# Order of loads and row turns at the entry of a mixture-of-experts stage

### What is the reference?

```python
# x: (8, 512, 256); E, K = 8, 2; DM, DE = 256, 704
y = _rmsnorm(x, rms_w)                                  # of _layernorm(x)
logits = jnp.einsum('bsd,ed->bse', y, gate_w)
vals, idx = jax.lax.top_k(logits, K)
w = jax.nn.softmax(vals, axis=-1)
w_full = jnp.einsum('bsk,bske->bse', w, jax.nn.one_hot(idx, E, dtype=x.dtype))
up = jnp.einsum('bsd,end->bsen', y, W1)
gate = jnp.einsum('bsd,end->bsen', y, W2)
h = jax.nn.silu(up) * gate
out = jnp.einsum('bsen,emn->bsem', h, W3)
comb = jnp.einsum('bsem,bse->bsm', out, w_full)
return x + comb
...
x = x + jnp.tanh(g_xattn[3]) * _L3_xattn_ref(_layernorm(x, axis=-1), ctx_1024, ctx_1024, ...)
x = x + jnp.tanh(g_ffn[3]) * _L3_ffn_ref(_layernorm(x, axis=-1), ...)
```

### What does the change do?

SyncE waits for the third early row tile before it loads the first two experts. ScalarE issues the first three row loads ahead of the residual of the sixth batch instead of behind it. In the early part of the block, the copy of the fifth row tile stands ahead of the seventh batch's residual; the loads of the first two regular tiles stand ahead of the fifth tile's silu, and the copy of the first regular tile ahead of the eighth batch's residual. TensorE turns the first regular tile ahead of the fourth early tile's output matmuls, without a wait of its own for the table.

```diff
@@ recips_sync
     if s.late_loads:
         busiest_expert_sync(sp, e, s.next)
+        sp.wait_ge(s.next.row_loaded_s[2], 16)
         for dst, src in s.next.loads:
             sp.dma_start(dst, src).then_inc(s.next.weights_loaded, 16)
@@ xattn_act, in the turns
         if route:
             ratios(n - 3)
             copy_ranks(n - 3)
+            if n == B:
+                for j in range(3):
+                    moe_load(act, e, s.next, j)
             residual(n - 3)
@@ moe_early_pe
         for part in range(3):
             moe_widen(pe, e, s, j, part)
-        if j + 1 < EARLY:
-            moe_turn_rows(pe, e, s, j + 1)
+        moe_turn_rows(pe, e, s, j + 1)
         moe_narrow(pe, e, s, j - 1)
 
 
 def moe_pe(pe, e, s):
     pe.wait_ge(s.sems["tiles_ready"], 1)
-    moe_turn_rows(pe, e, s, EARLY)
     for j in range(EARLY, MOE_TILES):
@@ moe_early_act
-    for j in range(3):
-        moe_load(act, e, s, j)
     moe_copy_row(act, e, s, 0)
     moe_silu(act, e, s, 0, 0)
...
     for part in range(2):
         moe_silu(act, e, s, 3, part)
+    moe_copy_row(act, e, s, 4)
     residual(B - 2)
-    moe_copy_row(act, e, s, 4)
     moe_result(act, e, s, 2)
-    for part in range(2):
-        moe_silu(act, e, s, 4, part)
-    residual(B - 1)
-
-
-def moe_act(act, order, e, s):
     act.wait_ge(s.sems["tiles_ready"], 1)
     for j in range(EARLY, EARLY + 2):
         moe_load(act, e, s, j)
+    for part in range(2):
+        moe_silu(act, e, s, 4, part)
     moe_copy_row(act, e, s, EARLY)
     moe_result(act, e, s, EARLY - 2)
+    residual(B - 1)
+
+
+def moe_act(act, order, e, s):
     for j in range(EARLY, MOE_TILES):
```

### What does the profiler show before the change?

How to read it: one execution, slowest core, us unless ns; L and a number is a source line. 1 busy time by engine, 2 the same in 40 slices (tenths; PEclk the granted TensorE clock), 3 DMA queues, 4 the chain that set the end, 5 groups by cost and what they waited for, 6 DMA issues and landing times.

```text
span 2426.0 us, 42355 instructions
## 1 busy us (share of the span) xinstructions
PE 2279.2 (94%) x16202; PEld 1661.9 (69%) x16202; DVE 1339.3 (55%) x3005; ACT 968.2 (40%) x2308; POOL 630.3 (26%) x555
## 2 busy tenths in 40 slices
PE   6987999999999998998999999988988999999998
PEld 4554677776666665554666765544656899999997
DVE  6775654774555556676466533348774444444442
ACT  2476555454444443343233322125664322222222
POOL 3454222262001002211232200015464322222222
PEclk8999999999999999999999999998997999999999
DMA  6124102121001000121001029600243732222221
GB/s 217 56 96 141 36 18 71 36 97 44 27 28 52 27 27 27 58 76 34 1 1 37 1 83 328 211 0 14 69 145 138 254 79 36 34 35 36 36 36 27
DMA packets 85271, 167.85 MB, mean 69 GB/s; under 512 B 12976, under 2 KB 65968, under 8 KB 82488
## 3 DMA queue, kind: packets, MB, share of 16 engines
q1 hardware_dynamic: 47928, 115.95, 14.3%
q0 software_dynamic: 16368, 26.23, 5.5%
q10 hardware_dynamic: 20784, 23.06, 3.1%
HBM read 120.43 MB, written 77.45 MB: 82 GB/s over the span
## 4 chain that ended last, share of the span: by engine, by line
PE 86%; DVE 8%; issue 2%; ACT 2%; DMA 2%; POOL 0%; SPq 0%; ACTq 0%; DVEq 0%; POOLq 0%
PE PS L2563 15%; PE PS L2610 7%; PE PS L3174 5%; PE PS L3186 5%; PE PS L1684 5%; PE PS L1702 4%; PE PS L3243 3%; PE PS L3208 3%; PE PS L2210 3%; PE PS L700 3%; PE PS L782 3%; PE PS L2238 3%; PE PS L3234 3%; PE PS L3269 3%; DVE mem L1250 3%; PE PS L3279 2%
## 5 line engine op out<-in xcount | busy, mean ns | idle before, releaser
L2563 PEld LDWEIGHTS PS<-ctx2T,x_all 128*128 128x128 f32 x2904 | 336.2, 193 | 4.2 <-issue 1.0
L2563 PE MATMUL PS<-ctx2T,x_all 128*128 128x128 f32 x2904 | 336.6, 276 | 0.8 <-issue 0.8
L2906 POOL DMA_INDIRECT out_x<-xnT,moe_small x71 | 128.5, 1810 | 395.7 <-ACT xnT L2718 340.2
L2610 PE MATMUL PS<-mem,moe_small 128*128 (+1 forms) x852 | 196.0, 380 | 1.3 <-ACT xnT L2718 0.8
L2610 PEld LDWEIGHTS PS<-mem,moe_small 128*128 128x128 f32 x852 | 156.6, 191 | 20.0 <-issue 1.9
L2879 DVE COPY x_all<-mem 128x2816 f32 x66 | 107.6, 1631 | 89.7 <-issue 88.4
L1250 DVE TENSOR_REDUCE mem<-PS 128x32 f32<-128x2048 f32 x48 | 109.9, 2290 | 85.2 <-PE PS L725 85.2
L3704 POOL TENSOR_TENSOR mem<-mem,moe_small 128x512 f32<-128x512 f32 x64 | 82.2, 1304 | 206.3 <-DVE moe_small L3569 206.3
L3559 DVE TENSOR_REDUCE moe_small<-PS 128x2 f32<-128x1024 f32 x64 | 78.4, 1226 | 101.4 <-PE PS L3234 101.4
L3384 ACT ACTIVATE mem<-PS,moe_small 128x128 f32<-128x128 f32 x256 | 89.8, 377 | 93.2 <-DVE moe_small L3554 93.2
L1702 PE MATMUL PS<-mem 128*128 128x256 f32 x512 | 118.7, 386 | 5.6 <-DVE x_all L1834 4.7
(11 more groups left out here) (418 smaller groups left out, 4611.3 us busy)
## 6 DMA issues: line engine op xcount, KB each, us to landing
slots<-in_trash_rows SPq DMA_DIRECT2D x8, 4290.0 KB, 63.4
mem<-in_L_ffn_experts SPq DMA_DIRECT2D x9, 2176.0 KB, 14.4
mem<-recips SPq DMA_DIRECT2D x41, 256.0 KB
xn<-slots ACTq DMA_DIRECT2D x53, 130.0 KB, 2.1
x_all<-in_x SPq DMA_DIRECT2D x8, 512.0 KB, 8.1
unit_rows<-moe_small ACTq DMA_DIRECT2D x8, 512.0 KB, 3.2
xn<-unit_rows SPq DMA_DIRECT2D x8, 512.0 KB, 4.4
mem<-unit_rows SPq DMA_DIRECT2D x8, 512.0 KB, 4.0
```

Source lines behind the costliest of these rows:

```text
L2563: last = e.nc.tensor.matmul(e.PS[:, moe_bank(j, part), c * P:(c + 1) * P], w[:, k, :], m.rowT[:, j % 2, k, :], start=k == 0, stop=k == KD - 1)
L2610: last = e.nc.tensor.matmul(e.PS[:, MOE_BANK_Y, 0:D], m.hT[:, j % 2, n, :], w[:, :, at:at + D], start=n == 0, stop=n == KE - 1)
L2906: e.nc.gpsimd.indirect_dma_start(s.T["out"], bass.IndirectOffsetOnAxis(s.token[:, j % 4:j % 4 + 1], 0), m.result[:, j % 4, :], None, compu ...
```

### How fast was the old version?

| what | value |
|---|---|
| median of three runs | 2428.5 us |
| the profiled execution's own time | 2428.24 us |
| span of its profile | 2426.0 us |
| mean granted TensorE clock | 0.973 |
| TensorE matmuls busy | 2279.2 us (94%) |
| VectorE, ScalarE, GpSimd busy | 1339.3, 968.2, 630.3 us |
| DMA share, 1810 to 1837 us | 0.54 |
| DMA share, 1837 to 1851 us | 0.89 |
| row loads `xn<-slots` on ScalarE's queue, 53, 130 KB each | 2.1 us to landing (median) |

### What was predicted before the run?

Latency was taken to bound the kernel where the change acts, with TensorE waiting. 10.3 + 1.5 + 5.6 - 1 = 16.4 us, so 2428.5 becomes 2412 us, likely 2405 to 2419.

### Faster or slower?

The edit saved 0.87% of the run time.

With the change the kernel takes 2409.21 us (median of six runs, 2401.62 to 2412.23) against 2428.55 us (six runs, 2426.78 to 2432.21): a ratio of 0.9913, 95% interval 0.9894 to 0.9933, so 16 to 26 us faster. The profiled execution took 2406.6 us, its span 2404.4 us.

What follows compares the result with a forecast made beforehand.

Steps and rivals of the forecast that it cites:

- The rival cause, ScalarE's own order: Wait-alone run: residual and store issued ahead delay the row; still over 8 us to land, kernel 2424 us or more.
- First gap: TensorE's idle 10.88 us ahead of the first row tile: first hidden matmuls near 1841.5 instead of 1851.81, 10.3 us.
- ScalarE would be the bound: First row tile: three loads, residual and row copy on ScalarE set the time, copy at about 1840.5 instead of 1851.0.
- Clock: First 44 hidden matmuls, 7.38 us after the idle stretch against 5.07 later: 1.5 of those 2.3 us counted as gain.
- Entry of the regular tiles: Ahead of the first regular tile: idle 3.13 and 0.76 us and 44 slow matmuls go, 5.6 us gained.
- The charge of 1 us: About 4 us of load issue ahead of the fifth tile's silu push later work to TensorE's edge: 1 us off.
- The rival, a time of 2432 us: ScalarE waits at regular rows' load for the seventh batch's scatter, eating the first gap's gain: 2432 us; slower 0.02.
- The late experts: First two experts' loads, issued behind the row loads: 40 us left before their first use.

### Why was the prediction right, and where its terms were off?

The main cause of the gain is that the first row tile no longer waits behind expert weights. Two loads of 2176 KB were issued 5.75 us ahead of the first row's; the row took 12.39 us to land, and TensorE stood idle for 10.88 us. With nothing changed but a wait that puts these loads behind the rows, a row landed in 2.3 us and the first hidden matmul came 7.63 instead of 17.78 us after the start of the last 24 projection matmuls. With one of the two loads ahead the row took 6.32 us and the first hidden matmul came after 11.71. The rival cause, ScalarE's own order (the residual and its 512 KB store ahead of the rows), is not the main one: with the rows ahead of them and the experts loaded as early as before, the row still took 11.37 us. It has a smaller share. While the experts are ahead, that order alone brought the first hidden matmul from 21.96 to 15.76 us, by one trace of each in which the experts were issued 1.84 and 1.88 us behind that start. On top of the wait it brought 2.2 us up to the fourth tile (36.14 to 33.94 us after that start).

The prediction was 2412 us (2405 to 2419) from a sum of 16.4 us; measured were 2409.21 us. The prediction was read from one trace, in which TensorE's mean granted clock in the 8 us ahead of the last 24 projection matmuls was 0.59. Five of the eight traces are of that kind; in the other three it was 0.89, and there the two expert loads, where nothing held them back, were issued 1.8 to 1.9 us behind the start of those matmuls instead of 1.5 to 2.0 ahead of it. Term by term:

- **First gap, 10.3 us: the idle time ahead of the first row tile.** The first hidden matmul came 17.78 and 18.26 us after the start of the last 24 projection matmuls before, and 7.06 with the change: 10.7 and 11.2 us. With 0.89 ahead it came after 21.96 us with only the entry of the regular tiles changed and 8.65 with the whole change: 13.3 us, a case that the prediction did not have. That ScalarE would be the bound then held: its row copy came 6.29 us after that start, where some 6.5 had been forecast. In the second trace of the change (0.89 ahead) it came after 7.88, because ScalarE first waited for the fifth batch's scatter and issued the first row 2.76 us behind that start, not 1.18.
- **Clock, 1.5 us: the first 44 hidden matmuls run at a higher clock.** They took 5.15 instead of 7.38 us: 2.2 us, so this term was sized too small. The granted clock was 0.65 in the idle stretch and 0.68 in those 44 before, and 1.00 after.
- **Entry of the regular tiles, 5.6 less 1 us: load and turn of the first regular tile move ahead.** From the fourth tile's hidden matmuls to the end the five traces with the old entry took 544.88 to 545.44 us, the three with the new one 539.60 to 540.34: by the means 545.2 and 539.9, 5.3 us against the 4.6 forecast. The charge of 1 us for ScalarE's loads ahead of the fifth tile's silu was too high: ScalarE does stand idle 3.99 us ahead of that silu, 2.39 of them for these loads, yet TensorE waits only 0.42 us, for the second regular tile's weight copy.
- **The rival, a time of 2432 us: ScalarE held at the regular rows' loads by the seventh batch's scatter.** It did not come: the first two regular rows were issued at 1874.48 us, and no wait of more than 0.5 us reached TensorE there.
- **The late experts, now loaded behind the rows.** They were issued at 1835.80 us and the first weight copy began at 1872.02: 36 us, where 40 had been forecast, and enough.

Summed from traces of one kind, the first gap with its clock is worth 13.1 us where the clock ahead was 0.59 (the fourth tile comes 47.0 us after the start of the last 24 projection matmuls before, the mean of two traces, and 33.94 after), and with the entry's 5.3 the sum is 18.3 us. Where it was 0.89, the first gap is worth 16.2 us (51.69 and 35.53), and the sum, an estimate as no trace of the whole kernel before is of that kind, is 21.5 us. The timed difference of 19.3 us has an interval of 16 to 26, which holds both. All three terms fell a little short of the traces, so no error of one made up for another.

The timed ratios of the parts do not add up: the wait alone measured 0.9922, the row order alone 0.9966, the entry alone 0.9968, together more than the whole's 0.9913. The wait and the row order are two ways out of the same landing, so they overlap, as the 6.2 us of the order alone and its 2.2 us on top of the wait show. The wait alone was timed at 15 to 23 us faster, where its trace (0.59 ahead) shows 11. More executions with 0.89 ahead among the timed ones could make that difference, but their clocks in this stretch are not on record, and it stays open. The start of the last 24 projection matmuls, ahead of everything that the change touches, moved by up to 9.7 us between the eight traces (1830.12 to 1839.85), so the shares are better read from that point.

### What carries over to other kernels?

A bulk load that is needed late should wait for the small load that is needed next, even when they are issued by different engines: look for a small transfer whose time to landing in one stretch is several times its median, and see what was issued shortly ahead of it anywhere. Count the clock with the wait that is removed, and check that the next engine in line doesn't become the bound right away; here it did, after 10 us. To tell apart parts worth a few microseconds where totals scatter by ten, measure from a fixed instruction just ahead of the change, and compare traces in which the clock ahead of it and the issue of the competing loads stand alike: here the unlike pair gave the row order 2.2 us and the like pair 6.2.

### What did the runs show of the hardware?

Behind both experts and the store, the first row landed at much the same time after the experts' issue, whenever it was issued itself: issued 5.75, 5.33 and 1.94 us behind them, in the two traces of the kernel before and in the one with only the entry of the regular tiles changed, it landed 18.1, 18.2 and 18.5 us after they were issued. That also accounts for the longest landing, 16.58 us in the last of the three: there the row was issued soonest after the experts. What counted was the place in ScalarE's own queue: with the row ahead of the store, issued 0.91 us behind the experts, it landed 12.3 us after their issue, about when the experts themselves did (12.7 us by the median), and some 6 us sooner than behind the store.

The backlog holds across queues. The 512 KB store on ScalarE's queue took 3.3 us where the wait alone held the experts back behind it and the rows, and 18.0 us with the whole change, where the experts are issued 0.16 us ahead of it on SyncE's queue. The Trainium skill's page "DMA: Bandwidth & Descriptors", section "Issuing engines are not separate DMA queues", says that transfers started by different engines run on the same 16 DMA engines and interleave; these two times agree.

A short wait may or may not lower TensorE's clock. In the windows view, the columns are the length, the busy time of each engine, then granted clock, DMA share and GB/s. Before, for the first 44 hidden matmuls:

```profile
1851.80:1859.20 7.40, 7.39 (x46) 7.40 (x47) 0.58 (x2) 4.04 (x8) 0.96 (x1) 0.68 0.11 38
```

With nothing changed but SyncE's wait, for the same 44 and for the 2.20 us ahead of them:

```profile
1844.90:1851.70 6.80, 6.78 (x46) 6.80 (x47) 3.71 (x17) 4.05 (x8) 4.89 (x5) 0.75 0.79 278
1842.70:1844.90 2.20, 0.42 (x3) 0.21 (x3) 2.10 (x11) 0.73 (x3) 1.84 (x2) 1.00 0.74 207
```

In the second trace of the whole change, likewise:

```profile
1842.40:1847.60 5.20, 5.18 (x46) 5.20 (x47) 3.28 (x16) 4.06 (x8) 3.49 (x4) 1.00 0.89 363
1840.20:1842.40 2.20, 0.02 (x1) 0.01 (x1) 2.10 (x11) 1.68 (x5) 1.89 (x2) 1.00 0.80 214
```

After 2.20 us with only 0.42 us of work the 44 ran at a mean of 0.75 of the full 2.4 GHz, so half of the time at 1.2 GHz; after 2.20 us with almost none they ran at 2.4 GHz throughout. The page "TensorE: Matmul & The Clock Gate" of the Trainium skill, section "What's actually happening", says that the gate follows how busy the array has lately been. The long wait before agrees with it (0.65 in the idle 10.8 us, then 0.68); these two short ones show that the length of one wait doesn't settle it.
